# Products with C of two of sixteen states moved to GpSimd in a selective scan

## What was changed

Two of the sixteen states (n = 5 and 12) have their product with C on GpSimd (`cmul`), in place in H; it takes C as a row spread by a DMA, not by TensorE, so B and C rows now go to DRAM together (32 rows a unit) and come back one by one through a ring of six single rows, in the order in which GpSimd uses them. The scan two steps after such a state is issued as two scans of half the width, each waiting for its own exponential. TensorE's spread of C is left out for these states.

```diff
@@ -113,6 +113,7 @@
     ph = Phase(nc, "a")
     S, upto = ph.sem, ph.upto
     N, CS, BP = 16, 480, 256
+    POOLED = (5, 12)
     CHUNK = [(c * CS, min(CS, L - c * CS)) for c in range(5)]
     ident = K["ident"]
     sz_dram = nc.dram_tensor("a_sz", (B, 128, 2, L), F32, kind="Internal").ap()
@@ -146,8 +147,8 @@
     du = ph.sb("du", [128, 2, 2, CS])
     stk = ph.sb("stk", [96, 2, CS], BF16)
     fb = ph.sb("fb", [105, CS])
-    NB, ND, NH, AHEAD = 3, 4, 4, 3
-    Bs = ph.sb("Bs", [128, NB, 2, CS])
+    NR, ND, NH, AHEAD = 6, 4, 4, 3
+    rows = ph.sb("rows", [128, NR, CS])
     dBu = ph.sb("dBu", [128, ND, 2 * CS + 2])
     H = ph.sb("H", [128, NH, 2 * CS + 2])
     sq = ph.sb("sq", [128, 2, BP])
@@ -159,7 +160,7 @@
 
     zb = zt[:, :, 0:CS]
     t1, szi = (zt[:, j, :].rearrange("p (j c) -> p j c", j=2) for j in range(2))
-    b_rows = nc.dram_tensor("a_brows", (80, N, CS), F32, kind="Internal").ap()
+    b_rows = nc.dram_tensor("a_brows", (80, 2 * N, CS), F32, kind="Internal").ap()
 
     pA = ph.ps("pA", [128, 3, 512])
     pC = ph.ps("pC", [128, 512])
@@ -199,9 +200,14 @@
         t = t[:, 0:2 * size(g) + 2]
         return t[:, ::-1] if units[g // N][2] else t
 
-    def factors(g):
+    def factors(g, turned=True):
         at = 512 * (g % 2 + 1) - size(g) - 1
-        return span(pAf[:, at:at + 2 * size(g) + 2], g)
+        t = pAf[:, at:at + 2 * size(g) + 2]
+        return span(t, g) if turned else t
+
+    def part(t, g, h):
+        t = t[:, h * (size(g) + 1):(h + 1) * (size(g) + 1)]
+        return t[:, ::-1] if units[g // N][2] else t
 
     def inner(t, g):
         low = 0 if units[g // N][2] else 1
@@ -409,6 +415,40 @@
         if 0 <= g < G:
             ph.put(kind, g)
 
+    def pooled(g):
+        return 0 <= g < G and g % N in POOLED
+
+    def last_spread(g):
+        while pooled(g):
+            g -= 1
+        return g
+
+    def weigh(g):
+        if pooled(g):
+            ph.put("cmul", g)
+        else:
+            put_at("hc", g)
+
+    def spread_c(g):
+        if not pooled(g):
+            put_at("c_spread", g)
+
+    def users(g):
+        return ([("cmul", g - 1)] if pooled(g - 1) else []) + ([("dbu", g + AHEAD)] if g + AHEAD < G else [])
+
+    row_users = [("dbu", g) for g in range(AHEAD)] + [user for g in range(G + 1) for user in users(g)]
+    loaded = [0]
+
+    def load_rows(done):
+        while loaded[0] < min(done + NR, len(row_users)):
+            kind, g = row_users[loaded[0]]
+            while ("b_store", (g // N,)) not in ph.rank:
+                crowded[0] = False
+                next(nxt)
+                further()
+            ph.put("row_load", loaded[0])
+            loaded[0] += 1
+
     def ready_for(u):
 
         b, o, d, ck = units[u]
@@ -418,15 +458,13 @@
     drain(first_maps())
     lent = {k: signals for signals, k in banks if k > 1}
     banks[:] = [(signals, k) for signals, k in banks if k < 2]
-    for p in range(NB):
-        ph.put("b_load", p)
+    todo, nxt, used = [rest_of_front()], iter(()), 0
+    load_rows(0)
     ph.put("exp", 0)
     for g in range(AHEAD):
         ph.put("dbu", g)
-        if g % 2:
-            ph.put("b_load", g // 2 + NB)
-    todo = [rest_of_front()]
-    nxt = iter(())
+        used += 1
+        load_rows(used)
     for g in range(G):
         u, n = divmod(g, N)
         if n == 0:
@@ -439,22 +477,16 @@
         ph.put("scan", g)
         put_at("exp", g + 1)
         ph.put("carry", g)
-        put_at("c_spread", g - 1)
+        spread_c(g - 1)
         put_at("add", g - 2)
-        put_at("hc", g - 1)
+        weigh(g - 1)
         put_at("dbu", g + AHEAD)
         if n == 1 and u:
             ph.put("y_out", u - 1)
         if n in (8, 10):
             ph.put("inject", u, n // 10)
-        if (g + AHEAD) % 2:
-            p = (g + AHEAD) // 2 + NB
-            if p < G // 2:
-                while ("b_store", (2 * p // N,)) not in ph.rank:
-                    crowded[0] = False
-                    next(nxt)
-                    further()
-                ph.put("b_load", p)
+        used += len(users(g))
+        load_rows(used)
         crowded[0] = n in (8, 10)
         next(nxt, None)
         while n == N - AHEAD - 1 and next(nxt, "end") != "end":
@@ -523,16 +555,18 @@
                     u = key[0]
                     z = CHUNK[units[u][3]][1]
                     sy.wait_ge(S("dts"), u + 1)
-                    sy.dma_start(b_rows[u, :, 0:z], fb[0:N, 0:z]).then_inc(S("b_stored"), 16)
-                elif kind == "b_load":
-                    p = key[0]
-                    u, n = divmod(2 * p, N)
+                    sy.dma_start(b_rows[u, :, 0:z], fb[0:2 * N, 0:z]).then_inc(S("b_stored"), 16)
+                elif kind == "row_load":
+                    i = key[0]
+                    what, g = row_users[i]
+                    u, n = divmod(g, N)
+                    z = size(g)
                     sy.wait_ge(S("b_stored"), 16 * (u + 1))
-                    if p >= NB:
-                        sy.wait_ge(S("dbu"), 2 * (p - NB) + 2)
-                    z = size(2 * p)
-                    sy.dma_start(Bs[:, p % NB, :, 0:z], b_rows[u, n:n + 2, 0:z].unsqueeze(0).broadcast_to([128, 2, z])
-                                 ).then_inc(S(f"b_loaded{p % NB}"), 16)
+                    if i >= NR:
+                        before, g0 = row_users[i - NR]
+                        sy.wait_ge(S(before), upto(before, g0))
+                    sy.dma_start(rows[:, i % NR, 0:z], b_rows[u, n + (N if what == "cmul" else 0), 0:z].unsqueeze(0)
+                                 .broadcast_to([128, z])).then_inc(S(f"row_loaded{i % NR}"), 16)
 
         @block.tensor
         def _(pe):
@@ -647,7 +681,7 @@
                     if n == 0:
                         pe.wait_ge(S("px_low"), u + 1)
                     if g:
-                        pe.wait_ge(S("hc"), g)
+                        pe.wait_ge(S("hc"), upto("hc", last_spread(g - 1)))
                     else:
                         wait_lent(pe, 5)
                     mm(pC[:, 0:size(g)], sel[:, 16 + n:17 + n].broadcast_to([96, 128]), stk[:, u % 2, 0:size(g)]
@@ -660,7 +694,10 @@
                     if g == 0:
                         wait_lent(pe, 6)
                         wait_lent(pe, 7)
-                    pe.wait_ge(S("hc"), g + 1)
+                    if pooled(g):
+                        pe.wait_ge(S("cmul"), upto("cmul", g))
+                    else:
+                        pe.wait_ge(S("hc"), upto("hc", g))
                     for h in range(2):
                         m = mm(pY[:, h, 0:size(g)], ident, inner(H[:, g % NH, :], g)[:, h, :], n == 0, n == N - 1)
                     m.then_inc(S(kind), 1)
@@ -744,15 +781,25 @@
                     g = key[0]
                     v.wait_ge(S("dbu"), g + 1)
                     v.wait_ge(S("joined"), g + 1)
-                    v.wait_ge(S("exp"), 2 * g + 2)
                     if g >= NH:
                         v.wait_ge(S("add"), g - NH + 1)
-                    v.tensor_tensor_scan(span(H[:, g % NH, :], g), factors(g), span(dBu[:, g % ND, :], g),
-                                         0.0, ALU.mult, ALU.add).then_inc(S(kind), 1)
+                    if pooled(g - 2):
+                        first = g % 2
+                        v.wait_ge(S("exp"), 2 * g + 1)
+                        v.tensor_tensor_scan(part(H[:, g % NH, :], g, first), part(factors(g, False), g, first),
+                                             part(dBu[:, g % ND, :], g, first), 0.0, ALU.mult, ALU.add)
+                        v.wait_ge(S("exp"), 2 * g + 2)
+                        v.tensor_tensor_scan(part(H[:, g % NH, :], g, 1 - first), part(factors(g, False), g, 1 - first),
+                                             part(dBu[:, g % ND, :], g, 1 - first), 0.0, ALU.mult, ALU.add
+                                             ).then_inc(S(kind), 1)
+                    else:
+                        v.wait_ge(S("exp"), 2 * g + 2)
+                        v.tensor_tensor_scan(span(H[:, g % NH, :], g), factors(g), span(dBu[:, g % ND, :], g),
+                                             0.0, ALU.mult, ALU.add).then_inc(S(kind), 1)
                 elif kind == "hc":
                     g = key[0]
                     z = size(g)
-                    v.wait_ge(S("c_spread"), g + 1)
+                    v.wait_ge(S("c_spread"), upto("c_spread", g))
                     v.wait_ge(S("carry"), g + 1)
                     v.wait_ge(S("scan"), g + 1)
                     v.tensor_tensor(inner(H[:, g % NH, :], g), inner(H[:, g % NH, :], g),
@@ -969,15 +1016,23 @@
                 elif kind == "dbu":
                     i = key[0]
                     u, n = divmod(i, N)
-                    z, p = size(i), i // 2
+                    z, q = size(i), row_users.index((kind, i))
                     if i >= ND:
                         g.wait_ge(S("scan"), i - ND + 1)
```

(18 more changed lines are left out.)

## The computation

```python
def step(h, inp):
    u_t, d_t, B_t, C_t = inp
    dA = jnp.exp(d_t[..., None] * A)
    h = h * dA + (d_t * u_t)[..., None] * B_t[:, :, None, :]
    y = jnp.einsum('bkdn,bkn->bkd', h, C_t)
    return (h, y)
...
xs = jnp.stack([x_hw, x_wh, x_hw[..., ::-1], x_wh[..., ::-1]], axis=1)
x_dbl = jnp.einsum('bkdl,kcd->bkcl', xs, x_proj_w)
dts, Bs, Cs = jnp.split(x_dbl, [R, R + N], axis=2)
delta = jax.nn.softplus(jnp.einsum('bkrl,kdr->bkdl', dts, dt_w) + dt_b[None, :, :, None])
A = -jnp.exp(A_logs)
out_y = _selective_scan(xs, delta, A, Bs, Cs, Ds)
```

## The kernel as it stood

| | before |
|---|---|
| time, median of 3 | 10572.75 us (10568.26 to 10582.32) |
| profiled execution, its time | 10576.72 us |
| its span | 10574.9 us |
| TensorE busy | 8964.3 us (85%) |
| VectorE busy | 7551.3 us (71%) |
| ScalarE busy | 6064.0 us (57%) |
| GpSimd busy | 5842.4 us (55%) |

### Profiler output for the unedited kernel

How to read it: one execution, slowest core, us unless ns; L and a number is a source line. 1 busy time by engine, 2 the same in 40 slices (tenths; PEclk the granted TensorE clock), 3 DMA queues, 4 the chain that set the end, 5 groups by cost and what they waited for, 6 DMA issues and landing times. The chain is left out here.

```text
span 10574.9 us, 163898 instructions
## 1 busy us (share of the span) xinstructions
PE 8964.3 (85%) x58878; PEld 4644.8 (44%) x58878; DVE 7551.3 (71%) x8522; ACT 6064.0 (57%) x12480; POOL 5842.4 (55%) x3881
## 2 busy tenths in 40 slices
PE   7888888888888877677788898988989998799997
PEld 3333333333333333466555555555555554433334
DVE  4999999999999999677666665655665664354442
ACT  4666666666766666222366666666666666333333
POOL 5888889988988888577433332222332321034441
PEclk8999999999999999899989999999999999889998
DMA  2222222222222222577400000000000000300004
GB/s 71 77 79 75 79 79 79 77 82 79 79 79 80 77 77 83 162 233 228 146 2 1 5 5 1 5 1 4 1 5 5 1 2 13 137 1 1 1 1 147
DMA packets 259099, 623.58 MB, mean 59 GB/s; under 512 B 26280, under 2 KB 114448, under 8 KB 255993
## 3 DMA queue, kind: packets, MB, share of 16 engines
q1 hardware_dynamic: 203672, 438.27, 12.5%
q0 software_dynamic: 51840, 169.91, 5.4%
q10 hardware_dynamic: 2784, 4.92, 0.1%
HBM read 572.09 MB, written 40.90 MB: 58 GB/s over the span
## 5 line engine op out<-in xcount | busy, mean ns | idle before, releaser
L978 POOL TENSOR_TENSOR a_dBu<-a_du,a_Bs 128x960 f32<-128x960 f32 (+1 forms) x1280 | 2716.1, 2145 | 221.2 <-DVE a_H L750 200.8
L750 DVE TENSOR_TENSOR_SCAN a_H<-a_pA,a_dBu 128x962 f32<-128x962 f32 (+1 forms) x1280 | 2653.8, 2073 | 108.2 <-ACT a_pA L919 55.6
L919 ACT ACTIVATE a_pA<-a_delta,a_al 128x480 f32<-128x480 f32 (+1 forms) x2560 | 1624.9, 639 | 1150.1 <-DVE a_H L750 1145.2
L541 PE MATMUL a_pY<-a_H,cst 128*128 128x480 f32 (+1 forms) x5120 | 2208.9, 553 | 34.5 <-ACT a_Y L936 34.5
L758 DVE TENSOR_TENSOR a_H<-a_H,a_pC 128x960 f32<-128x960 f32 (+1 forms) x1280 | 1395.0, 1090 | 84.0 <-PE a_pC L541 82.7
L541 PEld LDWEIGHTS a_pY<-a_H,cst 128*128 128x128 f32 x5120 | 974.5, 193 | 705.6 <-issue 538.8
L3433 POOL TENSOR_TENSOR e_P<-e_P 128x1024 f32<-128x1024 f32 (+1 forms) x240 | 454.8, 1920 | 954.7 <-ACT e_P L3404 950.2
L541 PE MATMUL a_pC<-a_stk,a_sel 96*128 96x480 bf16 (+1 forms) x1280 | 471.4, 368 | 515.7 <-DVE a_H L758 507.7
L2459 POOL TENSOR_TENSOR c_KF<-c_KF,c_dg 128x1056 f32<-128x1056 f32 x192 | 385.9, 2011 | 679.1 <-DVE c_MX L2219 677.7
L1089 POOL DMA_INDIRECT b_gath<-b_tab,b_idx x648 | 615.5, 950 | 248.6 <-issue 192.1
L3305 DVE TENSOR_REDUCE e_part<-e_slot 128x2 f32<-128x1024 f32 (+3 forms) x400 | 418.5, 1069 | 428.2 <-PE e_slot L3154 426.4
(11 more groups left out here) (481 smaller groups left out, 17508.4 us busy)
## 6 DMA issues: line engine op xcount, KB each, us to landing
a_Bs<-a_brows SPq DMA_DIRECT2D x512, 480.0 KB, 3.6
a_Bs<-a_brows SPq DMA_DIRECT2D x128, 384.0 KB, 3.4
d_W<-in_d_w SPq DMA_DIRECT2D x32, 1024.0 KB, 8.0
f_W<-in_f_w SPq DMA_DIRECT2D x32, 1024.0 KB, 8.4
b_tab<-b_TT SPq DMA_DIRECT2D x32, 576.0 KB, 12.0
b_gath<-b_tab,b_idx POOLq DMA_INDIRECT x648, 3.7
a_zt<-a_sz SPq DMA_DIRECT2D x36, 256.0 KB
a_sz<-a_zt SPq DMA_DIRECT2D x16, 480.0 KB, 4.9
```

The source lines that it names most:

```text
L541: return pe.matmul(out, lhsT, rhs, start=start, stop=stop, skip_group_check=True)
L750: v.tensor_tensor_scan(span(H[:, g % NH, :], g), factors(g), span(dBu[:, g % ND, :], g), 0.0, ALU.mult, ALU.add).then_inc(S(kind), 1)
L919: s.activation(pA[:, k, at:at + z], delta[:, u % 2, h, 0:z], ACT.Exp, scale=al[:, o + 2 * d, h, n:n + 1]).then_inc(S(kind), 1)
L978: g.tensor_tensor(inner(dBu[:, i % ND, :], i), du[:, u % 2, :, 0:z], Bs[:, p % NB, i % 2, 0:z].unsqueeze(1).broadcast_to([128, 2, z]), ALU ...
```

## Forecast, written ahead of the run

VectorE bounds the first phase, then GpSimd: 885 + 84 = 969 us busy plus some 18 idle make 987 of each 1,000 us, gaining 4.1 x 13 = 53 us. Forecast 10,520 us, 8 times in 10 between 10,445 and 10,620 us.

## Measured

The changed kernel takes 10786.95 us (median of 8, 10778.27 to 10791.7), the kernel before beside it 10573.96 us (10553.77 to 10588.59): 213 us more, ratio 1.02, 95% interval 1.0189 to 1.0211. The profiled execution has a span of 10790.0 us. The last scan of the first phase ends at 4483.9 us, in the kernel before at 4261.8 us, so all of the loss lies in that phase (222 us there, 215 us between the two spans).

A forecast was written before the change was run, and what follows sets the result against it.

The forecast's parts named there:

- The step that failed: First phase, per 1,000 us: VectorE 922 us, GpSimd 969 us, some 18 us idle, so 1,000 us become about 987.
- the forecast gain: First phase of about 4,240 us: 4.1 x 13 = 53 us gained.
- GpSimd's waits for slack: First phase, 300 to 4,000 us: waits of 172.4 us for scans and 153.4 us before one softplus product shrink.
- The way to the slower side: Projection's burst: late GpSimd stalls VectorE through TensorE, 112 us lost, about 10,630 us; slower by over 0.2%: 0.20.
- 1.09 forecast: First phase: each of 160 products with C taken from VectorE saves 1.09 us, 174 us in all.
- The single rows: Ring of B and C rows: single rows instead of pairs cost nothing on the path.
- 10 were estimated: VectorE, first phase: halving 160 scans hands back about 10 us.

## Looking back

### Why the prediction was wrong

The forecast was 10,520 us, faster, and the kernel got slower by 213 us.

**The main cause.** The product with C of state 12 was put behind the last softplus products of the next unit in GpSimd's order, in the one stretch where GpSimd has no time left. It starts 6.9 us after its scan; the addition on TensorE waits for it, the next spread of C waits behind that addition, and VectorE waits for the spread. The time from the start of state 15's scan to the next scan's start grows from 3.47 to 7.78 us, 340 us over the phase, more than the two removed products gave (86 and 87 us). With state 5 alone the kernel takes 10541.97 us, 0.34% faster than before; with 2 and 5, the same load for GpSimd, 10548.26 us; with 5 and 12, 10786.95 us.

**The step that failed** is the use of averages. The prediction took 1,000 us of the phase, came to 922 us of work for VectorE and 969 us for GpSimd, let some 18 us stay idle beside GpSimd's work, and so made 987 us of the 1,000. The two sums were fair as loads, and both engines in fact stayed below them (889 and 918 us). But the idle time is what was mis-sized, for a sum over 1,000 us says nothing of a stretch of 15 us. The trace of the kernel before had what was needed. GpSimd came to the place of state 12's product 6.5 us after the end of that state's scan, with the last three products for the next unit's delta and delta u (1.2 us each) ahead of it; to the place of state 5's product it came after 1.1 us. An estimate from that trace: 6.5 us, 2.1 us for the product, 1.7 us for TensorE's addition and 0.4 us for the next spread of C make 10.7 us, while VectorE ends the scan of state 15 9.7 us after that of state 12, and 1.1 us sooner with a product less. So VectorE would wait some 2.1 us in a mean unit at full clock, 166 us in all, and the forecast gain is gone.

The prediction also took GpSimd's waits for slack that would close once it was late. Its wait ahead of the softplus product did (153.4 to 13.1 us), its wait for VectorE's scans did not (172.4 to 180.1 us), as VectorE itself was held up.

**The way to the slower side was named, and priced far too low.** It was said that GpSimd, in order, might deliver the weighted state late in the projection's burst, TensorE would hold the next spread of C and VectorE would stall; 0.7 us each for 160 products gave 10,630 us, outside the stated range. The chain is just what the trace shows, but it is 79 times 4.31 us at one state and almost nothing at the other. The order of issue was in the list: the product of state 12 is issued at step 13, after step 12 has issued all that is left of the next unit's projection. The Trainium skill, PSUM — Partial Sum Buffer, section Engine vs sequencer instructions, states that the queues of ScalarE, VectorE and GpSimd are strictly first in, first out and that matmuls start and complete in program order; the trace agrees, with TensorE idle for 5.68 us at an addition while the spread behind it was free to go from 2326 on.

**A second loss that the prediction did not have: TensorE's clock.** Idle for 5.68 us behind the late product, TensorE was granted 0.51 of its clock (1.2 GHz) in one such stretch, and an addition took 3.54 us instead of 1.77 us on VectorE's path; over all units the addition of state 12 took 3.08 us, 1.71 us in the kernel before. With six useless matmuls (5.0 us) put into the gap the granted clock from 600 to 4,000 us rose from 0.95 to 1.00, the addition took 1.82 us, and the kernel took 10737.94 us, 49 us less, although the addition started 0.73 us later. The Trainium skill, TensorE: Matmul & The Clock Gate, section What's actually happening, puts the clock down to how busy the engine has been recently; these rows agree.

**What of the loss is order and what is load.** With only the product of state 12 moved ahead of those softplus products the kernel took 10672.94 us, 114 us less than the change and 98 us more than before: the scans then waited 112.7 us for products with B (25.5 us in the change). With TensorE's addition issued behind the next spread instead, it took 10751.08 us: the wait left the spread and stood at the next scan, which needs the addition's buffer. So here the late result could not be hidden by reordering its readers, since a buffer ties them. Of state 12's 245 us (the difference to state 5 alone) 114 us go with the order, part of them by the clock, as the addition then took 2.12 us. That the other 131 us are the stretch with too little room is read from the waits, and no run shows it by itself. The parts overlap and were not run together, so how they add up is left open, as is a full clock with the product in time.

**What held.** The moved products gave what was said: 1.08 us for each step (from one scan's start to the next) that lost one (1.09 forecast). The single rows cost nothing, as was said: alone, with 336,164 packets (259,099 before), they took 10564.95 us beside 10571.19 us. The shorter steps were given back in part where nothing was forecast: the step behind each (7 and 14) grew by 0.38 and 0.22 us, and with state 5 alone the gain in the time was 29 us of 84. In step 7 VectorE waited 18.4 us for exponentials (3.8 before) and 7.6 us for the spread of C (0.4 before), in step 14 16.9 us for the spread (3.4 before). The halved scans waited 5.2 us in all and took 0.04 and 0.03 us longer than whole ones, some 5 us in the phase where 10 were estimated. What the halves themselves are worth was not tried.

### What to carry to other kernels

Before work is moved to an engine that looks free, take, at every place of the loop where a piece of work could go, how long after its input is ready the engine comes to that place, and not its busy share over the loop. With the same number of products moved, the states at places 1.2 and 1.1 us behind their scans made the kernel 0.2% faster; with one at 6.5 us it was 2% slower. Then follow the in-order queues behind the moved work: a result that is late by some us stops every instruction behind its reader, and TensorE, idle for some us, may come back at half its clock (0.51 here). If such a wait moves from one reader to the next when the reader is issued later, the producer is what must change.

### What was not expected of the hardware

Adding 5.0 us of useless matmuls per unit ahead of a late dependency made the kernel 49 us faster (10737.94 against 10786.95 us), since the granted clock stayed at 1.00 and the addition behind took 1.82 us and not 3.08 us in the mean; 9.0 us of them made it 163 us slower. And 77,065 more DMA packets (30% more), with 0.4% more bytes, left the time where it was.
